# First two token groups of a cross-attention and mixture-of-experts kernel reordered, with PSUM banks of their own for the second group's scores and values

## What was changed

The steps of iterations 0 and 1 are taken out of the loops and written one by one in a new order on each engine; the loops begin at iteration 2. Group 1's scores and transposed probabilities go to bank 1 instead of bank 4, and its values to banks 2 and 3 instead of `xy`. TensorE does group 1's keys and transposes right after group 0's scores, and group 1's scores and values after group 0's attention product. VectorE does group 1's first statistics earlier, the maxima of group 0 ahead of the splits of the shared weights, and these splits between the first steps of group 0. GpSimd does the first norm of both groups ahead of the two triangular masks and the other constants, and the splits of the expert weights in another place among the norms. The waits inside the steps are as before, but for a new one of the first feed-forward matmul on group 1's values.

```diff
+        def score_bank(g):
+            return bank[1] if g == 1 else bank[4]
...
 # GpSimd
-            rstd1(0)
-            norm1(0)
+            for g in range(2):
+                rstd1(g)
+                norm1(g)
             nc.gpsimd.affine_select(out=tri[:, :], in_=ones_b[:, :], compare_op=ALU.is_gt, fill=0.0, base=0,
                                     pattern=[[1, P]], channel_multiplier=-1).then_inc(T.consts, 1)
             nc.gpsimd.affine_select(out=rest[:, :], in_=ones_b[:, :], compare_op=ALU.is_ge, fill=0.0, base=0,
...
-            rstd1(1)
-            norm1(1)
...
-            for i in range(NG):
+            split(0)
+            rstd1(2)
+            rstd2(0)
+            norm1(2)
+            number_rows(0)
+            for n in range(1, 3):
+                split(n)
+            rstd1(3)
+            norm1(3)
+            split(3)
+            for i in range(2, NG):
...
 # ScalarE, evac_values(g)
+                if g == 1:
+                    nc.scalar.copy(vb[0:K, 0:2 * VC], bank[2][0:K, 0:2 * VC])
+                    nc.scalar.copy(vb[0:K, 2 * VC:], bank[3][0:K, 0:2 * VC]).then_inc(T.v_sb, 1)
+                    return
...
-            for i in range(NG):
+            evac_keys(0)
+            evac_x(0)
+            evac_values(0)
+            nc.scalar.activation(warm[:, :], ones_f[:, :], ACT.Exp)
+            exponentials(0)
+            evac_keys(1)
+            evac_probs(0)
+            evac_x(1)
+            evac_values(1)
+            exponentials(1)
+            evac_hi(0)
+            evac_probs(1)
+            for i in range(2, NG):
...
 # VectorE
             dve.wait_ge(T.wgc_ps, 1)
             nc.vector.tensor_copy(wgc, bank[3][:, 0:E]).then_inc(T.wgc_sb, 1)
+            stats1(1)
             dve.wait_ge(T.fold_v_ps, 2)
             nc.vector.tensor_copy(vb[64:SC, :].rearrange("p (g c) -> p g c", g=G),
                                   bank[3][64:SC, 0:VC].unsqueeze(1).to_broadcast([SC - 64, G, VC])
                                   ).then_inc(T.vconst_ready, 1)
-            stats1(1)
-
+            maxima(0)
+            reciprocals(0)
+            stats1(2)
             dve.wait_ge(T.wshared_loaded, 32)
             for w in range(2):
                 base = E * 4 * F + w * 2 * F
                 nc.vector.tensor_copy(w12[:, base:base + F], ws_raw[:, w * F:(w + 1) * F]).then_inc(T.wsplit_hi, 1)
+            residual(0)
+            stats2(0)
+            att_logits(0)
+            choose_best(0)
             dve.wait_ge(T.wsplit_hi, 2)
             for w in range(2):
                 base = E * 4 * F + w * 2 * F
                 nc.vector.tensor_tensor(w12[:, base + F:base + 2 * F], ws_raw[:, w * F:(w + 1) * F],
                                         w12[:, base:base + F].bitcast(F32), ALU.subtract).then_inc(T.wsplit_lo, 1)
-
-            for i in range(NG):
+            maxima(1)
+            norm2(0)
+            choose(0)
+            stats1(3)
+            positions(0)
+            reciprocals(1)
+            low(0)
+
+            for i in range(2, NG):
...
 # TensorE, values(g)
+                if g == 1:
+                    for j in range(G):
+                        at = j % 2 * VC
+                        last = mm(bank[2 + j // 2][0:K, at:at + VC], cxT[g % 2][:, j * K:(j + 1) * K], fold_v[:, :],
+                                  start=True, stop=True)
+                    last.then_inc(T.v_ps, 1)
+                    return
...
 # TensorE, up(n)
                 if n == 0:
+                    pe.wait_ge(T.v_sb, 2)
                     pe.wait_ge(T.wsplit_lo, 2)
...
-            for i in range(NG):
+            values(0)
+            scores(0)
+            keys(1)
+            transpose_in(1)
+            transpose_probs(0)
+            attend(0)
+            scores(1)
+            values(1)
+            rank(0)
+            transpose_n2(0)
+            transpose_probs(1)
+            finish_count(0)
+            transpose_in(2)
+            keys(2)
+
+            for i in range(2, NG):
```

More of the change, by code:

```diff
@@ L432, in to_lists @@
                         oob_is_err=False).then_inc(listed[g % STAGES], 16)
-            for i in range(NG):
+            split(0)
[9 more added lines that the diff above has]
+            for i in range(2, NG):
                 if i >= 4:
                     to_lists(i - 4)
-                if i >= 1:
-                    rstd2(i - 1)
-                if i >= 2 and is_late(i - 2):
+                rstd2(i - 1)
+                if is_late(i - 2):
                     to_lists(i - 2)
@@ L445, in _ @@
                     norm1(i + 2)
-                if i >= 1:
-                    number_rows(i - 1)
+                number_rows(i - 1)
                 for n in halves(i)[1:]:
@@ L512, in exponentials @@
                 for j in range(G):
-                    last = nc.scalar.activation(pr[:, j * SC:j * SC + K], bank[4][:, j * KC:j * KC + K],
+                    last = nc.scalar.activation(pr[:, j * SC:j * SC + K], score_bank(g)[:, j * KC:j * KC + K],
                                                 ACT.Exp, bias=nmx[:, j:j + 1], scale=1.0,
@@ L527, in evac_probs @@
                     act.wait_ge(T.att_ps, g)
-                nc.scalar.copy(prT[0:SC, :], bank[4][0:SC, :]).then_inc(T.prT_sb, 1)
-            for i in range(NG):
+                nc.scalar.copy(prT[0:SC, :], score_bank(g)[0:SC, :]).then_inc(T.prT_sb, 1)
+            evac_keys(0)
[11 more added lines that the diff above has]
+            for i in range(2, NG):
                 a = i - 1
@@ L540, in _ @@
                 exponentials(i)
-                if a >= 0:
-                    evac_hi(a)
+                evac_hi(a)
                 evac_probs(i)
@@ L672, in maxima @@
                 dve.wait_ge(T.scores_ps, g + 1)
-                sc = bank[4][:, 0:G * KC].rearrange("p (g c) -> p g c", g=G)
+                sc = score_bank(g)[:, 0:G * KC].rearrange("p (g c) -> p g c", g=G)
                 nc.vector.tensor_reduce(nmx[:, :], sc[:, :, 0:K], AX.X, ALU.max, negate=True).then_inc(T.nmax_ready, 1)
@@ L744, in _ @@
                     inner(n)
[L745 to L749, removed]
+                residual(a)
+                att_logits(a)
+                stats2(a)
+                choose_best(a)
                 for n in chunks(i)[1:2]:
                     inner(n)
-                if a >= 0:
-                    choose(a)
+                choose(a)
                 if i + 2 < NG:
@@ L758, in _ @@
                 maxima(i)
-                if a >= 0:
-                    norm2(a)
-                    positions(a)
+                norm2(a)
+                positions(a)
                 reciprocals(i)
-                if a >= 0:
-                    low(a)
+                low(a)
                 if 0 <= d < NG - LATE:
@@ L925, in scores @@
                 for j in range(G):
-                    last = mm(bank[4][:, j * KC:(j + 1) * KC], xnT[:, j * P:(j + 1) * P],
+                    last = mm(score_bank(g)[:, j * KC:(j + 1) * KC], xnT[:, j * P:(j + 1) * P],
                               kT[:, j * KC:(j + 1) * KC], start=True, stop=True)
@@ L933, in transpose_probs @@
                 for j in range(G):
-                    last = tr(bank[4][0:SC, j * P:(j + 1) * P], pr[:, j * SC:(j + 1) * SC], ident)
+                    last = tr(score_bank(g)[0:SC, j * P:(j + 1) * P], pr[:, j * SC:(j + 1) * SC], ident)
                 last.then_inc(T.prT_ps, 1)
@@ L1027, in _ @@
                     up(n)
-                if a >= 0:
-                    attend(a)
+                attend(a)
                 for n in chunks(i)[1:2]:
@@ L1034, in _ @@
                     up(n)
-                if a >= 0:
-                    rank(a)
+                rank(a)
                 scores(i)
@@ L1041, in _ @@
                     down(d, 0)
-                if a >= 0:
-                    transpose_n2(a)
+                transpose_n2(a)
                 transpose_probs(i)
@@ L1046, in _ @@
                     down(d, 1)
-                if a >= 0:
-                    finish_count(a)
+                finish_count(a)
                 if i + 1 < NG:
```

## What the kernel has to compute

```python
def xattn(k, v, q, Wk, Wv, bv, Wq, bq, Wo, bo):
    kp = einsum('bsd,ed->bse', k, Wk)
    vp = einsum('bsd,ed->bse', v, Wv) + bv
    qp = einsum('bsd,ed->bse', q, Wq) + bq
    probs = softmax(einsum('bqd,bkd->bqk', qp, kp) / sqrt(128), axis=-1)
    return einsum('bqd,ed->bqe', einsum('bqk,bkd->bqd', probs, vp), Wo) + bo

def geglu(x, w1, w2, w3):
    return gelu(x @ w1) * (x @ w2) @ w3

def ffn(x, w1s, w2s, w3s, W1, W2, W3, Wg):
    xf = x.reshape(-1, 128)
    idx = argmax(xf @ Wg, axis=-1)
    final = zeros_like(xf)
    for e in range(8):
        final += where((idx == e)[:, None], geglu(xf, W1[e], W2[e], W3[e]), 0.0)
    return (geglu(xf, w1s, w2s, w3s) + final).reshape(x.shape)

x = x + xattn(ctx, ctx, layernorm(x), ...)
x = x + ffn(layernorm(x), ...)
```

## Baseline

| what | value |
|---|---|
| time, median of 3 runs | 474.89 us (474.62 to 475.25) |
| the profiled execution | 472.35 us, span 470.4 us |
| TensorE matmul (PE) busy | 436.1 us, 93% |
| VectorE (DVE) busy | 287.7 us, 61% |
| ScalarE (ACT) busy | 266.1 us, 57% |
| GpSimd (POOL) busy | 254.0 us, 54% |
| mean granted TensorE clock | 0.98 |

### Its profile

The page is one execution under the profiler, slowest core; times in us unless marked ns, Lnnn a source line. Parts: engine busy times, 40 slices in busy tenths (PEclk is TensorE's granted clock), DMA queues, the critical chain, the costliest instruction groups (busy, mean ns, idle before and its releaser), DMA issues. The chain is left out here.

```text
span 470.4 us, 10468 instructions
## 1 busy us (share of the span) xinstructions
PE 436.1 (93%) x3285; PEld 397.4 (84%) x3285; DVE 287.7 (61%) x798; ACT 266.1 (57%) x478; POOL 254.0 (54%) x393
## 2 busy tenths in 40 slices
PE   5588999999999999999898999999999999999992
PEld 5466888888888888778776899999999999999972
DVE  3446776566767677655674665666656566665533
ACT  2357656576565666556524566666666666666520
POOL 6976677777588778566760044434444334444430
PEclk9779999999999999999899999999999999999997
DMA  6222232123321232372246322322322232222005
GB/s 196 81 80 83 82 104 77 61 78 97 105 72 66 82 94 81 92 213 74 76 133 172 96 74 70 95 70 74 95 78 79 73 95 67 86 77 70 3 23 156
DMA packets 38056, 42.07 MB, mean 89 GB/s; under 512 B 4214, under 2 KB 31480, under 8 KB 38016
## 3 DMA queue, kind: packets, MB, share of 16 engines
q1 hardware_dynamic: 32016, 28.47, 21.5%
q0 software_dynamic: 5568, 12.63, 7.6%
q10 hardware_dynamic: 432, 0.48, 0.4%
HBM read 25.52 MB, written 16.95 MB: 90 GB/s over the span
## 5 line engine op out<-in xcount | busy, mean ns | idle before, releaser
L460 POOL DMA_INDIRECT y<-row_buf,res x78 | 76.1, 976 | 131.5 <-DVE row_buf L836 128.2
L1088 PE MATMUL bank<-xh,w_t 128*128 128x256 f32 x312 | 94.6, 303 | 1.1 <-DVE sg L829 1.1
L557 ACT CAST w_t<-w 128x1024 fp32r x78 | 81.4, 1045 | 12.2 <-issue 9.1
L1090 PE MATMUL bank<-xh,w_t 128*128 128x256 f32 x312 | 88.1, 282 | 0.0
L1089 PE MATMUL bank<-xl,w_t 128*128 128x256 f32 x312 | 88.0, 282 | 0.0
L829 DVE TENSOR_TENSOR sg<-sge,bank 128x512 f32<-128x512 f32 x78 | 53.4, 685 | 51.9 <-ACT sge L565 51.9
L565 ACT ACTIVATE sge<-bank 128x512 f32<-128x512 f32 x78 | 46.6, 597 | 61.6 <-PE bank L1090 58.9
L429 POOL DMA_INDIRECT token_rows<-stage,pos x64 | 64.2, 1003 | 26.1 <-issue 23.9
L706 DVE TENSOR_TENSOR sg<-sge,bank 128x512 f32<-128x512 f32 x64 | 43.6, 682 | 38.9 <-PE bank L973 21.1
L971 PE MATMUL bank<-parts_s,w 128*128 128x512 f32 x128 | 58.4, 456 | 4.5 <-ACT sge L504 4.3
L504 ACT ACTIVATE sge<-bank 128x512 f32<-128x512 f32 x64 | 38.4, 600 | 42.6 <-PE bank L973 41.1
(11 more groups left out here) (151 smaller groups left out, 778.4 us busy)
## 6 DMA issues: line engine op xcount, KB each, us to landing
res<-token_rows SPq DMA_DIRECT2D x39, 257.0 KB
res<-x SPq DMA_DIRECT2D x16, 256.0 KB, 3.8
raw<-L_ffn_W SPq DMA_DIRECT2D x16, 256.0 KB, 3.4
cxT<-ctx_t SPq DMA_DIRECT2D x16, 154.0 KB, 2.6
token_rows<-padding SPq DMA_DIRECT2D x9, 257.0 KB, 4.2
y<-row_buf,res POOLq DMA_INDIRECT x78
token_rows<-stage,pos POOLq DMA_INDIRECT x64, 2.9
res<-y SPq DMA_DIRECT2D x1, 768.0 KB, 4.8
```

The costliest lines, as they stand in the source:

```text
L460: nc.gpsimd.indirect_dma_start(out_rows, bass.IndirectOffsetOnAxis(ap=row_in[t.slot][:, j, 2 * D:ROW].bitcast(I32), axis=0), row_out[t.slo ...
L557: nc.scalar.copy(w12_t[t.slot % 2][:, w * 2 * F:(w + 1) * 2 * F], w12[:, bass.ds(e * (4 * F) + w * 2 * F, 2 * F)].bitcast(F32)).then_inc(T ...
L1088: mm(dst, hi, xh[q][:, :], start=True, stop=False)
L1090: last = mm(dst, lo, xh[q][:, :], start=False, stop=True)
```

## On the chip

Change in run time: +0.56%.

The kernel after takes 477.37 us (475.75 to 477.64, 8 runs) against 474.85 us of the kernel before on the same chip (473.71 to 475.68, 8 runs): ratio 1.0056, 95% interval 1.0044 to 1.0067. It is 2.5 us slower, where plus 0.7 was forecast; the time lies above the stated range.

The account below looks back on a forecast made before the run. TensorE, over 90% busy after start-up, was taken to move the end by what the first shared feed-forward matmul moves: 3.4 + 0.5 - 2.4 - 0.8 = plus 0.7 us, so 475.6 us, between 473.3 and 476.9 in 8 of 10 cases.

Parts of the forecast that it names:

- the move of GpSimd's weight splits: GpSimd's start-up: moving its weight splits buys nothing by itself, as TensorE doesn't wait for them; 0 us.
- one term of the sum: From group 0's attention product to its second norm's transposes: 7.5 us instead of 8.31, minus 0.8.
- this step, 3.4 us: TensorE's ranking-start matmul, waiting for masks made after the second group's norm: near 13.4 us instead of 9.96, plus 3.4.
- The gain: From group 0's scores to its attention product on TensorE: 3.85 us instead of 6.28, minus 2.4.
- The clock: Values and scores after TensorE's idle stretch: 8 products cost 0.3 to 0.9 us more at a lower clock, plus 0.5.
- The forecast's way to a faster kernel: TensorE keeps full clock from scores into first feed-forward matmuls, giving back 0.5 and about 1.3 us: 473.8 us; faster 0.22.

## Afterwards

### Why the prediction was wrong

The forecast was a slower kernel by 0.7 us, 475.6; it came out slower by 2.5 us, 477.37 (ratio 1.0056, 1.0044 to 1.0067). The direction was right and the size was not. The step that failed is the one that put the move of GpSimd's weight splits at nothing: it gave one term of the sum the wrong sign and left another out.

**The main cause of the loss.** TensorE starts late. Its ranking-start matmul, in front of the first values and scores, waits for two masks, and GpSimd makes them only after the second group's norm. It started at 13.57 us instead of 9.96. With the masks alone put back ahead of that norm, the kernel took 473.43 us where the kernel before took 475.80 on the same chip, ratio 0.9948 (0.9930 to 0.9965): from 0.56% slower to 0.52% faster. The forecast had this step, 3.4 us for the measured 3.61.

**Why the loss was larger than forecast.** GpSimd's splits of the expert weights and VectorE's steps collide. This was missing. The stretch from the first attention product to the transposes of the second norm was to get 0.8 us shorter, and it got 1.13 longer. VectorE's second norm of group 0 took 1.99 us instead of 1.10 and one small multiplication of the choice 1.18 instead of 0.19, together 1.88 us, while GpSimd normalized group 2 and split expert weights. The forecast had put the splits down as free, "as TensorE doesn't wait for them"; TensorE doesn't, but VectorE does, and TensorE waits for VectorE (6.33 us for the one-hot, the marks of each token's chosen expert). With two of the splits moved behind these steps the multiplication took 0.19 us and the stretch 7.91, 0.40 less than the 8.31 before the change; the norm still took 1.54 us beside GpSimd's norm of group 2. The same happened in iteration 2, which the forecast left unchanged: the norm took 2.48 us instead of 1.11, and the iteration 14.65 us instead of 13.34. With GpSimd's order changed so that neither step of VectorE meets a weight split, and the masks still late, the kernel took 474.71 us, ratio 1.0002 (0.9988 to 1.0016). With only the collision of iteration 2 gone it took 476.17 us, ratio 1.0033 (1.0018 to 1.0048). So the two collisions are worth 0.54%, some 2.6 us. Without them the interval, minus 0.6 to plus 0.8 us, holds the forecast of plus 0.7, but that is in part luck. The forecast let the end move by as much as the first matmul of the shared feed-forward, and this matmul started 2.25 us later in that kernel's profile than in the first one of the kernel before (32.03 and 29.78 us), and 3.80 later with the whole change (33.58), while the medians moved by about 0 and 2.5. Part of the difference is that the kernel before has such collisions too: a second profile of it lost 1.03 us to one in iteration 4, and against that profile the values of the last group started only 0.37 us later without the two collisions (225.68 and 225.31 us).

The Trainium skill, page "SBUF — State Buffer", section "SBUF: two separate sides", describes a pair of SBUF ports, an exclusive lock, for which a VectorE operation with two inputs in SBUF and a GpSimd operation that reads SBUF contend. The trace agrees: the multiplication, which has two such inputs, ended at 29.65 us and GpSimd's subtraction over it at 29.60.

**The gain was judged rightly.** The attention product was to come 2.4 us sooner behind the first group's scores; it came 2.81 us sooner (3.47 us instead of 6.28).

**The clock was half judged.** After 3.61 us without work TensorE ran values and scores at a granted clock of 0.50, the lower of its two levels (1.2 GHz), and this stretch took 0.98 us more; 0.5 was forecast. In the three other kernels that were profiled with the masks late it took the same 3.91 us, though their profiles show a granted clock of 1.00 there; that the clock made it long is read from one profile. The second cold stretch was not forecast: after the 6.33 us of waiting for the one-hot, the transposes up to the first feed-forward matmul took 0.89 us more, at 0.53 instead of 0.78. In this profile part came back at once: these first matmuls then had the full clock sooner after their start than before, and up to the values of group 2 the kernel gained 0.31 us. That doesn't belong to the change: with only GpSimd's order in iteration 2 altered, so the same order up to there, they ran at 0.55 and took 2.78 us up to the attention product instead of 1.62. The forecast's way to a faster kernel, that TensorE keeps the full clock from the scores on, didn't come about.

**What stays open.** In iteration 2 the weights reach GpSimd 0.14 us after VectorE's norm has begun (43.30 and 43.16 us) and 0.89 us after it before the change (40.55 and 39.66). The load was issued 1.53 us behind the start of group 2's values in both (40.58 and 37.09), and the split began 2.72 us after that instead of 3.46; why it landed sooner was not pursued. What the first collision costs at the end was seen only together with the second edit: alone, with two weight splits moved behind GpSimd's root of group 3, the kernel took 477.20 us, ratio 1.0040 (1.0020 to 1.0059), which can't be told from the change as it stands. Whether the first feed-forward matmuls ran at the low or the full clock differed between profiles with the same order up to there, by 1.2 to 1.3 us over six matmuls; what decides it stays open.

### What to carry to other kernels

When a step is moved ahead on one engine, list what now stands behind it and who waits for that: a mask of 0.29 us that TensorE needs first, behind a norm of 3.8 us, cost more than the whole reordering gained (1.08% by the ratios, against 0.52%). When GpSimd work is moved, look at what VectorE does in the same microseconds, even if nobody waits for the GpSimd work itself: here that was worth 0.54%. A small VectorE operation whose duration grows several times over in the trace, and ends with a GpSimd operation, is the sign.

### What was not expected of the hardware

A VectorE multiplication of 128x32 elements took 1.18 us beside a GpSimd subtraction of 128x512 and 0.19 us without it; a norm of four operations took 1.10, 1.54, 1.99 or 2.48 us, depending on what GpSimd ran at the time. And the clock can hide an earlier start in a profile: with two weight splits moved and the one-hot ready 1.55 us sooner (28.65 and 30.20 us), the first feed-forward matmuls started 1.38 us sooner, but at a granted clock of 0.50, and the attention product behind them came only 0.09 us sooner (35.11 and 35.20 us). Another kernel with the same order up to there and the one-hot ready at 28.77 us had them at the full clock, and that product at 33.65 us. So a single profile doesn't tell what such a start is worth.
